# Tridiagonalisation step: the update as D u' + u X', with X = D + u g

**Trace summary.** The page is one execution under the profiler, slowest core; times in us unless marked ns, Lnnn a source line. Parts: engine busy times, 40 slices in busy tenths (PEclk is TensorE's granted clock), DMA queues, the critical chain, the costliest instruction groups (busy, mean ns, idle before and its releaser), DMA issues.

```text
span 597.8 us, 10763 instructions; the slowest of 8 cores (596.0 to 597.8 us)
## 1 busy us (share of the span) xinstructions
PE 413.8 (69%) x2334; PEld 321.8 (54%) x2334; DVE 543.4 (91%) x3657; ACT 305.3 (51%) x943; POOL 219.8 (37%) x707
## 2 busy tenths in 40 slices
PE   5888887777766655443178574562069999999994
PEld 4766666555444333222167473451046888888872
DVE  6999999999999999998997998999977998989884
ACT  4444444445444445445387571122013687778874
POOL 5444444444444444434334330001001154554433
PEclk9999999999999999999995576555558999999997
DMA  5910000000000000000000000000000001110113
GB/s 86 214 43 1 2 1 2 1 1 2 1 2 1 2 2 2 1 2 1 0 2 1 3 2 0 1 2 1 1 0 2 0 2 35 33 34 18 35 33 83
DMA packets 7104, 9.69 MB, mean 16 GB/s; under 512 B 2317, under 2 KB 2949, under 8 KB 7039
## 3 DMA queue, kind: packets, MB, share of 16 engines
q1 hardware_dynamic: 7039, 9.01, 6.7%
HBM read 5.07 MB, written 3.93 MB: 15 GB/s over the span
## 4 chain that ended last, share of the span: by engine, by line
DVE 46%; PE 33%; POOL 7%; ACT 7%; issue 5%; DMA 0%; POOLq 0%; DVEq 0%
DVE inv_pivots L581 8%; DVE Qt L585 6%; PE bank L1347 5%; PE bank L1391 4%; PE bank L1352 3%; PE bank L1354 3%; DVE reflect_cols L507 3%; PE bank L1353 3%; DVE refl L409 3%; POOL mcol L1084 3%; PE bank L1372 3%; DVE reflect_cols L409 2%; PE bank L1587 2%; ACT mrow_outer L1170 2%; POOL refl L1091 2%
## 5 line engine op out<-in xcount | busy, mean ns | idle before, releaser
L1182 ACT ACTIVATE refl<-refl,scale_back 118x1 f32<-118x1 f32 (+58 forms) x118 | 34.7, 294 | 97.4 <-DVE scale_back L503 97.4
L1084 POOL TENSOR_SCALAR mcol<-refl 118x1 f32<-118x1 f32 (+58 forms) x118 | 33.4, 283 | 84.3 <-DVE refl L513 81.4
L1372 PE MATMUL bank<-ident,mcol 118*118 118x118 f32 (+58 forms) x118 | 38.5, 326 | 36.6 <-POOL mcol L1084 34.8
L581 DVE RECIPROCAL inv_pivots<-Qt 120x14 f32<-120x14 f32 x354 | 60.9, 214 | 0.3
L1391 PE MATMUL bank<-ident,refl 119*119 119x119 f32 (+58 forms) x118 | 38.9, 330 | 32.1 <-POOL refl L1091 32.1
L1087 POOL TENSOR_TENSOR A<-A,urow_outer 118x118 f32<-118x118 f32 (+58 forms) x118 | 36.9, 313 | 50.0 <-ACT urow_outer L1166 50.0
L1347 PE MATMUL bank<-refl,reflect_cols 119*119 119x2 f32 (+58 forms) x236 | 42.8, 250 | 12.0 <-DVE reflect_cols L409 8.3
L1347 PEld LDWEIGHTS bank<-refl,reflect_cols 119*119 119x119 f32 (+58 forms) x236 | 32.6, 192 | 33.1 <-DVE reflect_cols L409 33.1
L585 DVE TENSOR_TENSOR Qt<-Dl,inv_pivots 120x14 f32<-120x14 f32 x354 | 49.1, 174 | 0.0
L1347 PE MATMUL bank<-refl 119*119 119x6 f32 (+58 forms) x236 | 41.8, 248 | 5.8 <-DVE refl L409 3.6
L1372 PEld LDWEIGHTS bank<-ident,mcol 118*118 118x118 f32 (+58 forms) x118 | 17.4, 147 | 46.6 <-POOL mcol L1084 46.0
(11 more groups left out here) (423 smaller groups left out, 1491.2 us busy)
## 6 DMA issues: line engine op xcount, KB each, us to landing
x_all<-in_x_dram SPq DMA_DIRECT2D x4, 960.0 KB, 19.8
out_dram<-o SPq DMA_DIRECT2D x16, 240.0 KB, 2.4
w_s<-in_L_gnn_W_dram SPq DMA_DIRECT2D x2, 256.0 KB
b_s<-in_L_gnn_b_dram SPq DMA_DIRECT2D x1, 240.0 KB
wo_s<-in_L_gnn_wo_w_dram SPq DMA_DIRECT2D x1, 60.0 KB
gwb<-in_L_gnn_g_w_dram SPq DMA_DIRECT2D x1, 60.0 KB
phb<-in_L_gnn_ph_w_dram SPq DMA_DIRECT2D x1, 60.0 KB
thb<-in_L_gnn_th_w_dram SPq DMA_DIRECT2D x1, 60.0 KB
```

What stands on the lines that cost most here:

```text
L581: step(dve.reciprocal(inv_pivots[:, s, :], Qt[:, i - 1, s, :]))
L1084: pool.tensor_scalar(mcol[0:n, :], refl[0:n, GAP_COL, n - 1:n], -0.5, refl[0:n, D_COL, n - 1:n], ALU.mult, ALU.subtract).then_inc(nm_ready, 1)
L1182: act.activation(refl[0:r, U_BESIDE, r - 1:r], refl[0:r, U_HAT, r - 1:r], ACT.Copy, scale=scale_back[0:r, k + 1:k + 2]).then_inc(beside_re ...
L1372: te.transpose(bank[7][0:n, 0:n], mcol[0:n, :].broadcast_to([n, n]), ident[0:n, 0:n]).then_inc(mrow_done, 1)
```

**Timings so far.**

| what | value |
|---|---|
| time, median of 3 runs (range) | 599.47 us (599.28 to 600.11) |
| the profiled execution, its own time | 599.48 us |
| its span on the slowest core (all cores) | 597.8 us (596.0 to 597.8) |
| VectorE busy | 543.4 us, 91% |
| TensorE matmul busy | 413.8 us, 69% |
| ScalarE busy | 305.3 us, 51% |
| GpSimd busy | 219.8 us, 37% |
| first and last reciprocal of the steps on VectorE (L465, 118 of them) | starts at 8.2 and 279.0 us |

**Computes.**

```python
# one block over x (128, 120, 512); the second block is a product with a kernel of three hops
degv = A.sum(axis=0) + A.sum(axis=1) - jnp.diagonal(A)
dinv = degv ** (-0.5)
Ln = dinv[:, None] * (jnp.diag(degv) - A) * dinv[None, :]
_, U = jnp.linalg.eigh(Ln)                      # 120 x 120
agg = jnp.einsum('vn,bvd->bnd', U, features)
out = jax.nn.relu(agg @ W1 + b1) @ W2 + b2
# ... non-local block over out (softmax of theta phi, then g, wo, batch norm) gives z
return jnp.einsum('nv,bvd->bnd', U, z) + z
```

**Change tried.** The rank-two update was A - m u' - u m' up to signs, with m (`mcol`) made by GpSimd of GAP_COL and D_COL. Now it is D u' + u X': VectorE makes X = D + u g itself, with the gap g not halved, ScalarE scales one outer product by D, and TensorE transposes X. Signs are turned in the tables so that the updates add. GpSimd's mcol is gone. The guard (`deltaI` less the product vector) and `scale_back` move from VectorE to ScalarE, the guard into PSUM. U_AGAIN is gone, and the sums that use it shrink by an element. From 84 rows on, the product vector is made before the half sums, and D before the gap; below 84 rows the half sums come first and the gap comes before D.

```diff
     EPS = 1e-5
     STEPS = N - 2
     HALF = N // 2
+    WIDE = 84
...
-    (HALF_SIGN, INV_S, SIGNED_HALF_S, INV_ROOT, ROOT, INV_U1, INV_NORM, V_COL, V_GUARDED, SHARE, GAP, CHANGE) = range(12)
-    GAP_COL, D_COL, U_BESIDE, U_HAT, U_AGAIN, COLUMN_A, A_COLUMN, UNIT, ZERO = range(9)
+    HALF_SIGN, SIGNED_HALF_S, INV_S, ROOT, INV_ROOT, INV_U1, INV_NORM, V_COL, SHARE, GAP, CHANGE = range(11)
+    X_COL, U_BESIDE, U_HAT, COLUMN_A, A_COLUMN, UNIT, ZERO, D_COL = range(8)
...
-            dve.tensor_scalar(refl[0:last, A_COLUMN, last - 2:last - 1], A[0:last, last - 1:last], -1.0, None, ALU.mult).then_inc(acol_ready, 1)
+            dve.tensor_scalar(refl[0:last, A_COLUMN, last - 2:last - 1], A[0:last, last - 1:last], 1.0, None, ALU.mult).then_inc(acol_ready, 1)
             def reflect(k, n):
                 r = n - 1
-                dots, pairs, s_ = bank[1][0:n, 0:4], bank[1][0:n, 4:6], bank[1][0:n, 2:3]
+                dots, s_, pairs = bank[1][0:n, 0:3], bank[1][0:n, 1:2], bank[1][0:n, 3:5]
                 zcol, proj, old_diagonal = bank[0][0:n, 0:1], bank[2][0:n, 0:2], bank[3][0:r, n - 1:n]
-                (sign, inv_s, signed_half_s, inv_root, root, inv_u1, inv_norm, vcol, guard, share, gap_,
+                (sign, signed_half_s, inv_s, root, inv_root, inv_u1, inv_norm, vcol, share, gap_,
                  change) = (reflect_cols[0:n, i:i + 1] for i in range(CHANGE + 1))
-                pre, am = pair_scratch[0:n, :], refl[0:r, COLUMN_A, n - 1:n]
+                half_sums, guard, am = bank[1][0:n, 8:10], bank[5][0:r, 0:1], refl[0:r, COLUMN_A, n - 1:n]
+
+                def take_sign():
+                    step(dve.tensor_scalar(sign, pairs[:, 0:1], 0.0, 0.5, ALU.is_ge, ALU.subtract))
+                    return here()
+
+                def take_change():
+                    if k:
+                        dve.wait_ge(x_ready, k)
+                    step(ttr(scratch[0:n, 0:3], refl[0:n, X_COL:U_HAT + 1, n - 1], dots, change))
+                    return here()
+
+                def scale_product():
+                    stt(vcol, zcol, change, inv_root, ALU.add, ALU.mult).then_inc(v_ready, 1)
                 dve.wait_ge(dots_done, k + 1)
                 dve.reciprocal(inv_s, s_).then_inc(inv_s_ready, 1)
                 if k:
                     dve.wait_ge(beside_ready, k)
-                step(dve.tensor_scalar(sign, pairs[:, 0:1], 0.0, 0.5, ALU.is_ge, ALU.subtract))
-                signed = here()
-                if k:
-                    dve.wait_ge(dve_steps, mark['second', k - 1])
-                step(ttr(scratch[0:n, 0:4], refl[0:n, GAP_COL:U_HAT + 1, n - 1], dots, change))
+                signed = take_sign()
+                changed = take_change()
                 dve.wait_ge(dve_steps, signed)
                 step(dve.tensor_tensor(signed_half_s, s_, sign, op=ALU.mult))
                 scaled = here()
-
+                dve.wait_ge(z_done, k + 1)
                 dve.wait_ge(root_ready, k + 1)
                 step(dve.reciprocal(root, inv_root))
+                if n >= WIDE:
+                    dve.wait_ge(dve_steps, changed)
+                    scale_product()
                 dve.wait_ge(dve_steps, scaled)
-                step(stt(pre, inv_root.broadcast_to([n, 2]), signed_half_s, pairs, ALU.mult, ALU.add))
-                half_sum = here()
-                dve.wait_ge(z_done, k + 1)
-                stt(vcol, zcol, change, inv_root, ALU.add, ALU.mult).then_inc(v_ready, 1)
-                dve.wait_ge(dve_steps, half_sum)
-                step(stt(u1_norm[0:n, k, :], root.broadcast_to([n, 2]), sign, pre, ALU.mult, ALU.add))
+                step(stt(half_sums, inv_root.broadcast_to([n, 2]), signed_half_s, pairs, ALU.mult, ALU.add))
+                half_summed = here()
+                if n < WIDE:
+                    scale_product()
+                dve.wait_ge(dve_steps, half_summed)
+                step(stt(u1_norm[0:n, k, :], root.broadcast_to([n, 2]), sign, half_sums, ALU.mult, ALU.add))
                 divisors = here()
-                dve.wait_ge(v_ready, k + 1)
-                step(dve.tensor_tensor(guard[0:r], deltaI[0:r, r - 1:r], vcol[0:r], op=ALU.subtract))
                 dve.wait_ge(dve_steps, divisors)
                 dve.reciprocal(reflect_cols[0:n, INV_U1:INV_NORM + 1], u1_norm[0:n, k, :]).then_inc(inv_u1_ready, 1)
                 dve.wait_ge(inv_u1_ready, k + 1)
-                dve.tensor_tensor(refl[0:r, U_HAT:U_AGAIN + 1, r - 1], am.broadcast_to([r, 2]), inv_u1[0:r].broadcast_to([r, 2]),
-                                  op=ALU.mult).then_inc(u_ready, 1)
+                dve.tensor_tensor(refl[0:r, U_HAT, r - 1:r], am, inv_u1[0:r], op=ALU.mult).then_inc(u_ready, 1)
                 dve.wait_ge(proj_done, k + 1)
                 step(stt(share, inv_norm, proj[:, 0:1], proj[:, 1:2], ALU.mult, ALU.add))
                 shared = here()
-                dve.wait_ge(inv_s_ready, k + 1)
+                dve.wait_ge(guard_ready, k + 1)
                 step(stt(Db[0:n, k + 1:k + 2], proj[:, 0:1], inv_s, root, ALU.mult, ALU.mult))
                 measured = here()
                 dve.wait_ge(dve_steps, shared)
-                stt(refl[0:r, COLUMN_A, r - 1:r], refl[0:r, U_HAT, r - 1:r], share[0:r], guard[0:r], ALU.mult, ALU.add).then_inc(a_ready, 1)
-                dve.tensor_tensor(scale_back[0:n, k + 1:k + 2], inv_norm, root, op=ALU.mult).then_inc(scale_ready, 1)
-
-                dve.wait_ge(old_diagonal_done, k + 1)
-                dve.wait_ge(dve_steps, measured)
-                step(dve.tensor_scalar(gap_[0:r], Db[0:r, k + 1:k + 2], old_diagonal, -1.0, ALU.add, ALU.mult))
-                halved = here()
-                dve.wait_ge(scale_ready, k + 1)
-                step(stt(refl[0:r, D_COL, r - 1:r], refl[0:r, COLUMN_A, r - 1:r], scale_back[0:r, k + 1:k + 2],
-                         refl[0:r, A_COLUMN, r - 1:r], ALU.mult, ALU.add))
-                dve.wait_ge(dve_steps, halved)
-                step(dve.tensor_tensor(refl[0:r, GAP_COL, r - 1:r], refl[0:r, U_HAT, r - 1:r], gap_[0:r], op=ALU.mult))
-                mark['second', k] = here()
+                stt(refl[0:r, COLUMN_A, r - 1:r], refl[0:r, U_HAT, r - 1:r], share[0:r], guard, ALU.mult, ALU.add).then_inc(a_ready, 1)
+
+                def take_gap():
+                    dve.wait_ge(old_diagonal_done, k + 1)
+                    dve.wait_ge(dve_steps, measured)
+                    step(dve.tensor_tensor(gap_[0:r], old_diagonal, Db[0:r, k + 1:k + 2], op=ALU.subtract))
+
+                def take_column_change():
+                    dve.wait_ge(scale_ready, k + 1)
+                    dve.wait_ge(acol_ready, k + 1)
+                    dve.wait_ge(a_ready, k + 2)
+                    stt(refl[0:r, D_COL, r - 1:r], refl[0:r, COLUMN_A, r - 1:r], scale_back[0:r, k + 1:k + 2],
+                        refl[0:r, A_COLUMN, r - 1:r], ALU.mult, ALU.add).then_inc(d_ready, 1)
+
+                if n >= WIDE:
+                    take_column_change()
+                    take_gap()
+                    dve.wait_ge(dve_steps, here())
+                else:
+                    take_gap()
+                    take_column_change()
+                    dve.wait_ge(d_ready, k + 1)
+                stt(refl[0:r, X_COL, r - 1:r], refl[0:r, U_HAT, r - 1:r], gap_[0:r], refl[0:r, D_COL, r - 1:r],
+                    ALU.mult, ALU.add).then_inc(x_ready, 1)
...
             for k in range(STEPS + 1):
                 n = N - 1 - k
                 if k:
-                    pool.wait_ge(dve_steps, mark['second', k - 1])
                     pool.wait_ge(A_ready, k)
-                    pool.tensor_scalar(mcol[0:n, :], refl[0:n, GAP_COL, n - 1:n], -0.5, refl[0:n, D_COL, n - 1:n],
-                                       ALU.mult, ALU.subtract).then_inc(nm_ready, 1)
                     pool.wait_ge(urow_outer_ready, k)
-                    pool.tensor_tensor(out=A1[0:n, 0:n], in0=A[0:n, 0:n], in1=urow_outer[0:n, 0:n], op=ALU.subtract).then_inc(A1_ready, 1)
+                    pool.tensor_tensor(out=A1[0:n, 0:n], in0=A[0:n, 0:n], in1=urow_outer[0:n, 0:n], op=ALU.add).then_inc(A1_ready, 1)
                     pool.wait_ge(A1_ready, k)
                     pool.wait_ge(mrow_outer_ready, k)
                     if k < STEPS:
-                        pool.tensor_tensor(out=refl[0:n, A_COLUMN, n - 2:n - 1], in0=mrow_outer[0:n, n - 1:n], in1=A1[0:n, n - 1:n],
-                                           op=ALU.subtract).then_inc(acol_ready, 1)
-                    pool.tensor_tensor(out=A[0:n, 0:n], in0=A1[0:n, 0:n], in1=mrow_outer[0:n, 0:n], op=ALU.subtract).then_inc(A_ready, 1)
+                        pool.tensor_tensor(out=refl[0:n, A_COLUMN, n - 2:n - 1], in0=A1[0:n, n - 1:n], in1=mrow_outer[0:n, n - 1:n],
+                                           op=ALU.add).then_inc(acol_ready, 1)
```

(34 more changed lines are left out.)

**After the run.** Slower: a run takes 2.6% more time than it did.

| kernel | median us | ratio to before, 95% interval |
|---|---|---|
| before | 599.5 | |
| after | 615.4 (614.86 to 615.6, 4 runs) | 1.0258 (1.0246 to 1.0271) |

What follows compares the result with a forecast made beforehand. Two nearly tied loops of waits bound each step; in large blocks the second loop and TensorE's queue. 599.5 less 4.2 us (large blocks), about 0 in small steps, plus 0.3 in the ends: 595.6 us, range 591.5 to 600.5.

Steps and rivals of the forecast that it cites:

- X waits for D: Small steps, before the next reciprocal: X needs the gap and finished D, putting 0.10 to 0.15 us there where the gap comes late.
- the guard's slot: In the 83 smaller steps the guard's slot (0.07 us) leaves VectorE's chain; 0.05 us of gain from it is eaten by X.
- the gain of the second loop: Small steps, loop through column change, mcol, transpositions and outer product: mcol's 0.29 us goes; the loop gains 0.1, eaten by X.
- The order with the product vector first from 84 rows on: Steps above 84 rows: product vector one slot earlier, counted within the mean gain of 0.12 us a step.
- The gain in large blocks: 35 steps above 84 rows: 0.07 to 0.22 us each, mean 0.12, 4.2 us in all, as mcol's 0.30 us goes.
- a floor of 2.53: Large blocks: dots and z products hold TensorE, so the next transposition cannot come under 2.53 us after the last.
- The way to the other side that was named: Guard late on ScalarE delays the new column, X's wait costs 0.05 us in 83 small steps; no gain above: 603.6 us.

**Why the prediction was wrong.**

The forecast was 595.6 us, faster with 0.67; the kernel took 615.4, above the range. Its list of what moves was right, its account of what VectorE pays for it was not. X is the column D + u g that VectorE now makes itself, of the column change D, the reflector u and the gap g; z is the product of the matrix with the new column.

**Missed altogether: the second wait on the root's reciprocal.** The change puts the wait for the z product onto the reciprocal that also waits for the square root. The forecast gave this wait no term. It is an instruction in VectorE's queue, and here it held the wait that ends last, that for the root: 0.09 us from the square root to the reciprocal instead of 0.02, 0.064 us in every step, 7.5 us over 117 steps. Moving that one line back brought the kernel from 615.4 to 602.5 us, 8.0 us of it by the earlier reciprocal and most of the rest by reflectors that no longer meet GpSimd's addition (below). Adding one wait that is long met to the kernel before cost 5.6 us and 118 instructions. This is the first main cause.

**Right in kind, wrong in size: X waits for D.** The forecast saw that X must wait for a finished D where the product with the gap did not, and that it stands in front of the next reciprocal. It took this as cancelled by the guard's slot and the gain of the second loop, 0.03 us at most either way in each small step. With the wait for z put back, that came true between 40 and 83 rows (2.289 us a step, 2.307 before the change), and failed below 40 rows (2.241 against 2.072), where there was nothing to set against it. As the change stands, new column to next reciprocal grew there by 0.170 us, 6.3 us in 37 steps, and by 0.035 us between 40 and 83 rows, 1.5 us. Under 40 rows, means before and after: new column to gap 0.199 and 0.175 us, gap to D 0.130 and 0.152, D to the product or X 0.135 and 0.251, from there to the reciprocal 0.080 and 0.137. So the wait for D costs 0.12 us and X's longer form 0.06, together a little more than the 0.10 to 0.15 of the forecast; D's two further waits cost about the 0.02 that `scale_back` gave back. The slot of the guard hardly came back there either: from u_norm to the divisors' reciprocal it is 0.23 us between 10 and 29 rows, 0.25 before, since that reciprocal now waits for u_norm's end. (In larger blocks this stretch fell more, from 0.317 to 0.237 us between 40 and 83 rows, but the half sums also moved from SBUF to PSUM, and no run parts the two.) With X's sum given to GpSimd the kernel took 601.5 us: 8.7 us of the 13.9 came back between new column and reciprocal, 4.7 in the reflectors. This is the second main cause.

**Missed altogether: the reflector meets GpSimd's addition.** With each delay on VectorE, the reflector came to begin just behind GpSimd's last matrix addition. In the kernel after, 28 reflectors that begin 0.01 to 0.04 us behind it take 0.31 us on average, 30 that begin 0.01 to 0.04 us ahead of it 0.165, and 25 that begin 0.08 to 0.15 us behind it 0.15. The sum beyond 0.155 us is 5.8 us, 0.8 before the change. The order with the product vector first from 84 rows on, which was counted as a gain, cost 3.0 us through this: with the order of the small steps everywhere the kernel took 612.4 us. Only in the ten largest steps did that order gain, 0.07 us each.

**The gain in large blocks: about half as large, and lost again as the change stands.** Forecast were 0.12 us in each of 35 steps, from two transpositions 2.75 us apart before the change and a floor of 2.53 that TensorE's order was said to set. But 2.75 was the longer of two alternating distances: the next was 2.56, and the ten largest steps took 2.674 us on average. With the wait for z back, the 36 steps from 84 rows on take 2.507 us instead of 2.573, 0.066 each, 2.4 us. As the change stands, 2.651. Its 2.57 us at 112 rows are close to the floor, but it is VectorE's chain that ends last there.

**The way to the other side that was named**, 603.6 us, had X's wait, and the guard late on ScalarE. The wait was part of it; the guard was not: share to new column is 0.260 to 0.265 us before and after.

Main cause of the outcome: VectorE's serial chain in a step got longer, by a wait instruction in front of the root and by X's wait for D, and both pushed the reflector onto GpSimd's addition. With the three edits that undo this (wait for z moved back, X added by GpSimd, one order for all steps) the kernel took 594.2 us, 21.2 less and 5.5 under the kernel before. That what is left gains through the shorter path to X's transposition and the guard's slot is argued from the traces and was not run by itself.

**What to carry to other kernels.**

Count the waits on each operation of a latency-bound chain: let each carry one, put a second one on an operation with slack, or on one whose turn comes later, and read the instruction count and the queue's rows for the ones that were split off. Folding an operation into the next (X = D + u g) saves an instruction, but in a chain it turns two independent operations into a dependent pair; leave the sum to an engine off the chain. When two edits yield less together than one by one, look for an operation that meets another engine's.

**What the runs showed of the hardware.**

A second wait on a VectorE operation is an instruction of its own, and costs about 0.07 us where the chain has no slack, even if it was met long before (10763 to 10881 instructions, 0.43 to 0.50 us). In front of D, whose three waits take one such row, the step from the gap to D grew by 0.02 us only (0.130 to 0.152 under 40 rows), since VectorE is busy with the gap (0.15 us) at that place anyway.

A VectorE product of two SBUF operands of 1 element a partition takes 0.15 us by itself and 0.31 when it begins 0.01 to 0.04 us behind a GpSimd addition in SBUF. The Trainium skill (SBUF — State Buffer, SBUF: two separate sides) states a port pair shared by the two engines as an exclusive lock: a VectorE operation with two SBUF inputs, or a GpSimd operation that reads SBUF, gets it for the whole instruction if it starts first, and the other is fully blocked. The trace agrees. Of the 64 reflectors in the kernel after that begin 0.01 to 0.15 us behind the addition, 42 are lengthened (0.16 to 0.40 us), and every one of them ends 0.01 to 0.02 us after the addition does, at 25 rows as at 99. The other 22 take 0.15 us; they begin late in additions of 0.18 to 0.22 us, all in blocks of at most 24 rows, and end after them anyway. Spans on GpSimd are rough, but these ends agree within 0.02 us.
